# Layer 1 attention: row maxima turned by VectorE, bank jobs spaced evenly; waits between the first layer's scatters

### What does this kernel compute?

```python
# layer 0, feed-forward
top_p, top_i = jax.lax.top_k(probs, TOPK)
...
y = jnp.einsum('ne,enc->nc', combine, out_e)
s1 = xf @ shared_fc1.T
s2 = xf @ shared_fc2.T
shared = jax.nn.silu(s1) * s2 @ shared_proj.T
y = y + jax.nn.sigmoid(xf @ shared_gate_w.T) * shared
# layer 1, attention
scores = jnp.einsum('bhqd,bhkd->bhqk', q, k) * inv_sqrt_d
scores = scores + attention_mask
...
w = jax.nn.softmax(scores.astype(jnp.float32), axis=-1).astype(q.dtype)
attn_output = jnp.einsum('bhqk,bhkd->bhqd', w, v)
...
a_scores = jnp.einsum('bhqd,bhkd->bhqk', q, a_k) * inv_sqrt_d
a_scores = jnp.tanh(gate) * jax.nn.softmax(a_scores.astype(jnp.float32), axis=-1).astype(q.dtype)
attn_output = attn_output + jnp.einsum('bhqk,bhkd->bhqd', a_scores, a_v)
```

### What was edited?

In layer 1's attention the turn of the maxima leaves TensorE and the shared bank. VectorE turns the 128 by 32 tile in 32 by 32 blocks, so that block c, the tokens 32c to 32c+31, lies on 32 partitions of its own with the heads as rows. The split runs on 128 partitions by 32 columns, and each of the three terms is sent as four transfers, one per block, so a batch has 12 transfers where it had 3. The remaining jobs of the shared bank get half steps two apart. In layer 0, every group of four scatters but the first waits until another up-projection of the shared expert is done; the last group waits for the eighteenth.

```diff
@@ layer 0, pool_program
         for k in range(2):
             pool.wait_ge(*slots_ready.at(k + 1))
             for b in range(NB):
+                if b % 4 == 0 and (k or b):
+                    pool.wait_ge(*upped.at(LATE - 7 + 4 * k + b // 4))
                 pool_scatter(b, k)
@@ layer 1, tiles
-    top_full, top_rest = mem.f32(P, H1), mem.f32(P, H1)
-    top_row = [[mem.bf16(P, H1) for _ in range(3)] for _ in range(2)]
+    top_full, top_rest = mem.f32(32), mem.f32(32)
+    top_row = [mem.bf16(3 * 32) for _ in range(2)]
@@ TensorE
-    def pe_turn_top(b):
-        pe.wait_ge(*a_maxed.at(4 * b + 4))
-        pe_take_pro(top_kept, b + 1)
-        pe.transpose(pro_bank[0:H1, 0:P], top_t[b % 2], m.ident).then_inc(*top_turned.up())
-            pe.wait_ge(*top_in[b % 3].at(48 * (b // 3 + 1)))
+            pe.wait_ge(*top_in[b % 3].at(192 * (b // 3 + 1)))
-        for at, work in ((-26, pe_adapter_keys), (-24, pe_turn_x), (-22, pe_queries), (-16, pe_keys)):
+        for at, work in ((-28, pe_adapter_keys), (-24, pe_turn_x), (-22, pe_queries), (-16, pe_keys)):
-        for at, i, work in ((-4, 0, pe_turn_top), (-2, 0, pe_values), (4, 1, pe_turn_top), (7, 1, pe_values), (18, 0, pe_project_out), (29, 1, pe_project_out)):
+        for at, i, work in ((-2, 0, pe_values), (6, 1, pe_values), (18, 0, pe_project_out), (28, 1, pe_project_out)):
@@ VectorE
+    def dve_turn_top(b):
+        dve.wait_ge(*a_maxed.at(4 * b + 4))
+        if b:
+            dve.wait_ge(*top_left.at(b))
+        dve.transpose(top_full, top_t[b % 2]).then_inc(*top_turned.up())
             if 0 <= u + 2 < NS:
                 dve_self_scores(u + 2)
+            if 0 <= u + AHEAD < NS and (u + AHEAD) % 4 == 3:
+                dve_turn_top((u + AHEAD) // 4)
@@ ScalarE
-    def act_keep_top(b):
+    def act_hi_top(b):
         act.wait_ge(*top_turned.at(b + 1))
         if b >= 2:
-            act.wait_ge(*top_in[(b - 2) % 3].at(48 * ((b - 2) // 3 + 1)))
-        if b:
-            act.wait_ge(*top_left.at(b))
-        act.activation(top_row[b % 2][0], pro_bank[0:H1, 0:P], ACT.Copy).then_inc(*top_hi.up())
-        act.activation(top_full, pro_bank[0:H1, 0:P], ACT.Copy).then_inc(*top_kept.up())
+            act.wait_ge(*top_in[(b - 2) % 3].at(192 * ((b - 2) // 3 + 1)))
+        act.activation(split_cols(top_row[b % 2], 3)[:, 0], top_full, ACT.Copy).then_inc(*top_hi.up())
-        for at, work in ((-25, act_keep_adapter), (-23, act_keep_x)):
+        for at, work in ((-27, act_keep_adapter), (-23, act_keep_x)):
-        for i, at in enumerate((-24, -20, -14)):
+        for i, at in enumerate((-26, -20, -14)):
...
@@ SyncE
         for i in range(3):
-            sp.dma_start(stack_raw["q"][b % 3].bitcast(BF16)[ONES_AT + i:ONES_AT + i + 1, :], top_row[b % 2][i]).then_inc(*top_in[b % 3].up(16))
+            row = stack_raw["q"][b % 3].bitcast(BF16)[ONES_AT + i:ONES_AT + i + 1, :].rearrange("i (h c t) -> i h c t", h=H1, c=4)
+            for c in range(4):
+                sp.dma_start(row[:, :, c, :], split_cols(top_row[b % 2], 3)[32 * c:32 * c + 32, i]).then_inc(*top_in[b % 3].up(16))
```

More of the change, by code:

```diff
@@ L1652, in l1_attention @@
     a_scored, a_maxed = m.mark("a_scored"), m.mark("a_maxed")
-    top_turned, top_hi, top_kept = m.mark("sums_turned"), m.mark("sums_ready"), m.mark("top_kept")
+    top_turned, top_hi = m.mark("sums_turned"), m.mark("sums_ready")
     top_left, top_mid, top_lo = m.mark("f_u_read"), m.mark("f_scales"), m.mark("f_rounded")
@@ L1980, in act_mid @@
         act.activation(split_cols(part_t[n % 2], 3)[:, 1], tmp, ACT.Copy).then_inc(*p_mid.up())
-    def act_keep_top(b):
+    def act_hi_top(b):
         act.wait_ge(*top_turned.at(b + 1))
         if b >= 2:
-            act.wait_ge(*top_in[(b - 2) % 3].at(48 * ((b - 2) // 3 + 1)))
-        if b:
-            act.wait_ge(*top_left.at(b))
-        act.activation(top_row[b % 2][0], pro_bank[0:H1, 0:P], ACT.Copy).then_inc(*top_hi.up())
-        act.activation(top_full, pro_bank[0:H1, 0:P], ACT.Copy).then_inc(*top_kept.up())
+            act.wait_ge(*top_in[(b - 2) % 3].at(192 * ((b - 2) // 3 + 1)))
+        act.activation(split_cols(top_row[b % 2], 3)[:, 0], top_full, ACT.Copy).then_inc(*top_hi.up())
     def act_mid_top(b):
         act.wait_ge(*top_left.at(b + 1))
-        act.activation(top_row[b % 2][1], top_rest, ACT.Copy).then_inc(*top_mid.up())
+        act.activation(split_cols(top_row[b % 2], 3)[:, 1], top_rest, ACT.Copy).then_inc(*top_mid.up())
     def act_projected(b):
@@ L2026, in act_pro_slot @@
                 act_mid(3 * pair + i)
-        for at, i, work in ((-3, 0, act_keep_top), (-2, 0, act_mid_top), (-1, 0, act_values), (5, 1, act_keep_top), (6, 1, act_mid_top), (8, 1, act_values),
-                            (19, 0, act_projected), (30, 1, act_projected)):
+        for at, i, work in ((-3, 0, act_hi_top), (-2, 0, act_mid_top), (-1, 0, act_values), (5, 1, act_hi_top), (6, 1, act_mid_top), (7, 1, act_values),
+                            (19, 0, act_projected), (29, 1, act_projected)):
             pair = in_pair(g, at)
@@ L2088, in pool_rest_top @@
         pool.wait_ge(*top_hi.at(b + 1))
-        pool.wait_ge(*top_kept.at(b + 1))
-        pool.tensor_tensor(top_rest, top_full, top_row[b % 2][0], ALU.subtract).then_inc(*top_left.up())
+        pool.tensor_tensor(top_rest, top_full, split_cols(top_row[b % 2], 3)[:, 0], ALU.subtract).then_inc(*top_left.up())
     def pool_lo_top(b):
         pool.wait_ge(*top_mid.at(b + 1))
-        pool.tensor_tensor(top_row[b % 2][2], top_rest, top_row[b % 2][1], ALU.subtract).then_inc(*top_lo.up())
+        pool.tensor_tensor(split_cols(top_row[b % 2], 3)[:, 2], top_rest, split_cols(top_row[b % 2], 3)[:, 1], ALU.subtract).then_inc(*top_lo.up())
     def pool_mask(b):
@@ L2128, in pool_pro_slot @@
         for at, i, work in ((-6, 0, pool_mask), (-3, 0, pool_rest_top), (-2, 0, pool_lo_top), (2, 1, pool_mask), (5, 1, pool_rest_top), (6, 1, pool_lo_top),
-                            (20, 0, pool_add), (31, 1, pool_add)):
+                            (20, 0, pool_add), (30, 1, pool_add)):
             pair = in_pair(g, at)
```

### What does the profiler show before the change?

The page is one execution under the profiler, slowest core; times in us unless marked ns, Lnnn a source line. Parts: engine busy times, 40 slices in busy tenths (PEclk is TensorE's granted clock), DMA queues, the critical chain, the costliest instruction groups (busy, mean ns, idle before and its releaser), DMA issues. The chain is left out here.

```text
span 1966.2 us, 35976 instructions
## 1 busy us (share of the span) xinstructions
PE 1713.8 (87%) x12221; PEld 1180.4 (60%) x12221; DVE 1329.6 (68%) x4195; ACT 942.1 (48%) x2227; POOL 790.5 (40%) x957
## 2 busy tenths in 40 slices
PE   6889988959997889898897787788999999988998
PEld 2444444636665777777675555455777777766445
DVE  7888873614346888787737888874577677666446
ACT  1666664202332777777634555433444444443352
POOL 3333321164664666665434554211133423333340
PEclk7999999989998999999988999799999999998899
DMA  4354421146964334344024543009000000030767
GB/s 109 93 128 97 103 55 46 57 155 218 296 186 99 85 83 90 80 87 93 3 88 107 138 129 91 26 1 325 30 24 30 32 9 3 13 97 19 239 204 307
DMA packets 180437, 200.41 MB, mean 102 GB/s; under 512 B 86500, under 2 KB 150129, under 8 KB 176928
## 3 DMA queue, kind: packets, MB, share of 16 engines
q1 hardware_dynamic: 161920, 155.92, 29.3%
q0 software_dynamic: 15168, 41.54, 6.2%
q10 hardware_dynamic: 3168, 0.66, 0.2%
HBM read 131.88 MB, written 75.44 MB: 105 GB/s over the span
## 5 line engine op out<-in xcount | busy, mean ns | idle before, releaser
L539 DVE TENSOR_REDUCE sbuf<-psum 128x2 f32<-128x512 f32 x256 | 165.0, 685 | 37.6 <-PE psum L352 36.5
L190 POOL TENSOR_TENSOR sbuf<-sbuf 128x1 f32<-128x1 f32 x128 | 73.4, 576 | 272.4 <-DVE sbuf L182 272.2
L2013 ACT ACTIVATE sbuf<-psum 128x512 f32<-128x512 f32 x256 | 138.2, 593 | 71.1 <-PE psum L1764 69.1
L3829 ACT ACTIVATE sbuf<-psum,sbuf 128x128 f32<-128x128 f32 x256 | 113.7, 455 | 89.2 <-DVE sbuf L3641 89.1
L681 ACT ACTIVATE sbuf<-psum 128x1024 f32<-128x1024 f32 x128 | 130.3, 1021 | 38.1 <-PE psum L374 30.6
L3921 POOL DMA_INDIRECT l_slot_inputs<-sbuf x96 | 97.5, 1015 | 102.2 <-DVE sbuf L3712 77.2
L3466 PE MATMUL psum<-sbuf 128*128 128x256 f32 x512 | 124.5, 387 | 4.9 <-DVE sbuf L3659 4.9
L352 PE MATMUL psum<-sbuf 112*128 112x256 bf16 x512 | 104.6, 289 | 14.7 <-DVE sbuf L539 7.4
L3392 PE MATMUL psum<-sbuf 128*128 128x256 f32 x512 | 116.6, 381 | 0.8 <-ACT sbuf L3793 0.8
L1889 DVE CUSTOM_DVE_ANT_0 sbuf<-psum,sbuf 128x128 f32<-128x128 f32 x512 | 112.6, 285 | 0.7 <-PE psum L1743 0.6
L3392 PEld LDWEIGHTS psum<-sbuf 128*128 128x128 f32 x512 | 96.8, 191 | 20.5 <-issue 8.6
(11 more groups left out here) (436 smaller groups left out, 4482.5 us busy)
## 6 DMA issues: line engine op xcount, KB each, us to landing
l_pair_outputs<-sbuf SPq DMA_DIRECT2D x24, 512.0 KB, 7.1
sbuf<-in_l_gu_pairs SPq DMA_DIRECT2D x32, 384.0 KB, 8.4
sbuf<-l_pair_outputs SPq DMA_DIRECT2D x16, 768.0 KB, 16.2
sbuf<-l_q_parts SPq DMA_DIRECT2D x16, 384.0 KB
l_q_parts<-sbuf SPq DMA_DIRECT2D x64, 96.0 KB, 2.2
sbuf<-l_q_parts SPq DMA_DIRECT2D x32, 192.0 KB
l_k_parts<-sbuf SPq DMA_DIRECT2D x64, 96.0 KB, 2.2
sbuf<-l_k_parts SPq DMA_DIRECT2D x32, 192.0 KB
```

The lines of the kernel that those rows point to most:

```text
L539: dve.tensor_reduce(top3[:, 2 * hp:2 * hp + 2, c], score_bank[v % 2].rearrange("p (j t) -> p j t", j=2), AXX, ALU.max, negate=True).then_i ...
L2013: act.activation(e_t[i % 4][:, h * BANK:(h + 1) * BANK], turn_bank[:, h * BANK:(h + 1) * BANK], ACT.Exp).then_inc(*exped.up())
L3829: last = act.activation(e_t[u % 3][:, j * P:(j + 1) * P], score_bank[:, j * P:(j + 1) * P], ACT.Exp, bias=mt[:, j:j + 1], scale=rq[:, lo + ...
```

### What were the times without the change?

| what | us |
|---|---|
| median of three runs | 1972.88 (1969.15 to 1977.67) |
| profiled execution, its time and its span | 1967.49, 1966.2 |
| TensorE busy over the span | 1713.8 (87%) |
| VectorE, ScalarE, GpSimd busy | 1329.6, 942.1, 790.5 |
| 600 to 960 us (layer 1 attention): TensorE, VectorE, ScalarE, GpSimd busy | 316.39, 284.93, 247.27, 206.53 |
| TensorE's turn of the maxima (L1732), 16 times | median 0.272 each |
| 415 to 425 us (layer 0, scatters): TensorE busy | 0.00 |

### What was predicted before the run?

The matmul engine's in-order program was taken to set the pace in both places. From 1973 us: 12 off for layer 0, 16 off for banks and turns, 49 added for the send (59 less 10), giving 1994 us; range 1955 to 2025.

### Did it help?

The edit cost 4.5% of the run time.

The changed kernel takes 2060.24 us (median of 10 runs, 2052.08 to 2066.16) against 1970.6 us (10 runs, 1962.95 to 1977.67): the ratio is 1.0451, with a 95% interval of 1.0429 to 1.0473. It is slower, by about 90 us. The prediction was 1994 us, and its range ended at 2025 us.

What follows compares the result with a forecast made beforehand.

Steps and rivals of the forecast that it cites:

- the cause that the prediction had named: Second-layer attention: twelve transfers of the split maxima per batch, about 0.6 us each whatever their bytes, make PE wait; 59 us new.
- slack read from the old schedule: Second-layer attention: maxima land some 8 us after the send began, PE wants them after 3.0 or 5.0 us; 4 on average.
- the 16 us booked as the gain of freed bank slots and turns: Second-layer attention: bank jobs stop colliding, up to 7.3 us; 16 turns, 4 us, leave PE; with smaller bank waits 16 us off.
- the send itself: Second-layer attention: twelve transfers cost about 6 to 7 us, the last landing some 8 us after the send began.
- the 22 us that freed bank slots and relief elsewhere were to give apart from the turns: Second-layer attention: bank waits' share of the 16 us without the turns' 4 us, plus 10 us that other waits give back.
- 12 us were forecast: First layer: waits between scatter groups shorten ScalarE's two stalls without ending them; of PE's 22 us, 12 come back.
- 59 forecast: Second-layer attention: PE's wait for the maxima is 64 us over 16 batches, 5 us already waited today, so 59 new.
- 4 less was forecast, for the turns: Second-layer attention: 16 turns of the maxima at 0.27 us, 4 us, leave PE.

### Why was the prediction wrong?

The direction, slower, was right and came from the cause that the prediction had named; the size was not right. From its base of 1973 us 21 us were forecast, and about 90 came.

**The main cause** is the one that was named: the row maxima, split into three terms, go out in twelve transfers per batch instead of three, they pass SyncE's queue one after the other, and TensorE's in-order program stands until the last has landed. Its wait for them grew from 6.6 to 111.7 us. With the changed kernel's twelve transfers merged into three the time fell from 2060.24 to 1964.68 us; with the three transfers of the old kernel cut into twelve, and nothing else, it rose from 1969.55 to 2079.74 us. The Trainium skill, "DMA: Bandwidth & Descriptors", section "Rules for kernel authors", says to merge many small transfers into one, and not to split one into partition halves, since the halves share the same transfer engines and so run one after the other. The trace agrees on the order (1.81 us for 3 transfers from 128 partitions each, 7.5 to 8.4 us for 12 from 32 each), but does not show that reason: while PE stood for such a send, from 653.9 to 662.6 us, the transfer engines were busy 0.04 of the time on average, and it was SyncE's queue that spent 7.8 us on the twelve.

**The step that failed first: slack read from the old schedule.** The prediction let a send land 8 us after its start and charged PE's wait against 3.0 and 5.0 us between the start of a send and PE's need of it, 4 us of wait a batch. Measured were 7.0 us a batch (111.7 over 16). Over the first fourteen batches PE was ready 1.6 us after the send began, on average, and not 4.0; in six of the seven even ones among them, counted from one, it was 0.3 us or less. It is the rest of the change that ate the slack, and not the twelve transfers: with the old schedule and twelve transfers PE was ready 3.7 us after the start on average, and with the new schedule and three transfers 1.6 us.

What moved can be read in the step ahead of the second batch's wait, first in the old kernel, then in the one with three transfers and the rest as changed (start, duration, instruction, idle time before it; the first line of each is the transposed adapter matmul of that step):

```profile
649.10 0.64 PE L1775 MATMUL psum<-sbuf 128*128 128x128 bf16 x8
...
649.58 1.94 PE L1694 MATMUL psum<-sbuf 128*128 128x256 f32 x8
...
653.78 1.13 PE L1724 MATMUL psum<-sbuf 128*128 128x256 f32 x4 [1.36 <-ACT sbuf L1957]
```

```profile
638.71 0.64 PE L1772 MATMUL psum<-sbuf 128*128 128x128 bf16 x8
...
642.22 1.16 POOL L2056 TENSOR_TENSOR sbuf<-sbuf 128x512 f32<-128x512 f32 x1
...
643.35 0.24 POOL L2095 TENSOR_TENSOR sbuf<-sbuf 128x32 bf16<-128x32 f32 x1
```

From the end of the first of these matmuls to PE's being ready for the maxima it took 7.9 us in the old kernel (649.74 to 657.64) and takes 4.6 us in the new schedule (639.35 to 643.91). The projection of the adapter keys (L1694, 1.94 us) is now done two half steps earlier, and the wait of 1.36 us for the shared bank is gone: 3.3 us together. The send starts only 0.6 us earlier, 4.3 us after that matmul instead of 4.9, since GpSimd's last part of the split (L2095) now stands behind a subtraction of 1.16 us (L2056) that moved into its half step. In the batch after it the split was done at 665.5 us, but a store of query parts held SyncE's queue until 666.18 us, and the send began at 666.23 us. So the 16 us booked as the gain of freed bank slots and turns could not arrive at the end: PE got to the wait earlier and stood there longer. With three transfers and the rest as changed, the attention takes 345 us where the old one, with only the scatter waits added, takes 337 us: the wait for the send is 34.9 us against 3.7 us, which is more than the bank waits and the turns had cost.

**The second: the clock was left out of the sum.** TensorE's granted clock over the attention fell from 0.97 to 0.85. Behind fifteen of the sixteen waits, 4.7 to 9.3 us long, eight matmuls took 1.03 or 1.04 us instead of 0.64. Behind one of 8.7 us the granted clock was 0.50 for the next 5 us (662.6 to 667.6), the lower of its two levels, 1.2 and not 2.4 GHz. PE's busy time rose by 21.0 us although 16 turns of 0.27 us had left it, so the lower clock cost about 25 us by this estimate; no run measured it alone. The Trainium skill, "TensorE: Matmul & The Clock Gate", Part 1, says that the clock is gated by how busy the array has lately been; the trace agrees, as the granted clock went from 1.00 to 0.50 within that wait of 8.7 us.

**A smaller one: the send itself.** It was put at 6 to 7 us, with its end seen by PE 8 us after its start; it took 7.5 to 8.4 us, 0.63 to 0.70 us a transfer, and PE went on 8.7 to 9.6 us after the start.

**What held.** Other waits shrank by 22 us (29.8 to 7.8 us, all but the wait for the send), close to the 22 us that freed bank slots and relief elsewhere were to give apart from the turns. In layer 0, 12 us were forecast; the scatter waits alone are worth 15.5 us. They were expected to shorten ScalarE's stalls, not to end them, and 36.0 us became 6.5 us; PE gained less than it had lost, since it then waits 5.6 us (9.7 us in the changed kernel) for the scattered rows.

In sum for the attention: wait for the send +105 (59 forecast), other waits -22, PE's busy time +21 (4 less was forecast, for the turns): 104 us. In these two traces the attention starts 10 us earlier, which leaves 94; the medians differ by 90.

What stays open: what ScalarE stands for while the scatters run unthrottled. The trace names no engine, and it shows no packet that loaded instructions from 420 to 425.5 us or from 435 to 443 us, around the ends of its two stalls (425.1 and 442.0 us). And the 10.6 us that remain with three transfers were not measured apart: the lines above show the moved bank jobs at work in one batch, and what VectorE's turn adds was not tested alone.

### What carries over to other kernels?

Count transfers, not bytes, where an engine waits for a chain of small ones: here each costs its queue about 0.6 us, so a layout that needs four times as many transfers needs that much more lead. Slack that is read from the old trace is only good if nothing upstream of the waiting engine gets faster in the same change; when it does, its gain is the first thing the new wait eats. A job that a change moves out from in front of a wait was part of that wait's slack: here 3.3 us of it left, and the slack of that batch fell from 3.0 to 0.3 us. And price a new wait of TensorE with the matmuls behind it: here 16 waits of 3.8 to 9.3 us came with about 25 us more of TensorE's own time, by estimate.

### What did the runs show of the hardware?

The cost of one small transfer on SyncE's queue hardly depends on its shape: 0.60 us for 128 partitions by 64 B (three took 1.81 us), 0.63 us for 32 partitions by 64 B (twelve took 7.5 us), and 0.68 us for 8 partitions by 256 B (twelve took 8.17 us), the fewest pieces and the longest time. Quite unexpected was how much a pause between scatters gives. In the old kernel GpSimd issued the 32 scatters one per 1.28 us, with 0.30 us idle ahead of each. With only the waits added, the idle time ahead of a group of four became 0.40 to 1.19 us six times and 2.30 us once, and ScalarE's stalls beside them went from 36.0 to 6.5 us. In the traces of five kernels, the two without these waits show 36.0 and 36.1 us, the three with them 6.5, 7.2 and 7.2 us.
